# A two-layer vision transformer kernel: patches in 6 steps with a separate bias matmul, and expert inputs with features in rows

**Profiler page.** The page is one execution under the profiler, slowest core; times in us unless marked ns, Lnnn a source line. Parts: engine busy times, 40 slices in busy tenths (PEclk is TensorE's granted clock), DMA queues, the critical chain, the costliest instruction groups (busy, mean ns, idle before and its releaser), DMA issues. The chain is left out here.

```text
span 4979.0 us, 127158 instructions
## 1 busy us (share of the span) xinstructions
PE 4620.7 (93%) x41344; PEld 3756.8 (75%) x41344; DVE 3096.4 (62%) x7253; ACT 2408.9 (48%) x4414; POOL 1868.4 (38%) x2948
## 2 busy tenths in 40 slices
PE   5899999999999999999999999999999999999996
PEld 4677777777777777777777777777777777777774
DVE  4556666666666666666656656656666666666653
ACT  1444544544544544554554555445445455455452
POOL 2333443443433433433433433433333434333331
PEclk8899999999999999999999999999999999999997
DMA  3344444444544544544544544554444444444431
GB/s 65 67 87 89 86 86 88 88 85 87 89 84 86 89 85 86 88 87 84 89 87 85 89 87 84 89 88 80 88 90 81 88 89 84 87 89 86 86 80 41
DMA packets 504371, 419.97 MB, mean 84 GB/s; under 512 B 115646, under 2 KB 485445, under 8 KB 504318
## 3 DMA queue, kind: packets, MB, share of 16 engines
q1 hardware_dynamic: 468798, 337.86, 32.7%
q0 software_dynamic: 24576, 77.09, 12.7%
q10 hardware_dynamic: 10944, 4.33, 0.5%
HBM read 118.61 MB, written 21.80 MB: 28 GB/s over the span
## 5 line engine op out<-in xcount | busy, mean ns | idle before, releaser
L1185 DVE TENSOR_REDUCE mx<-ps 98x4 f32<-98x788 f32 (+2 forms) x1536 | 1288.1, 870 | 579.9 <-PE ps L695 575.8
L990 ACT ACTIVATE P<-ps 99x788 f32<-99x788 f32 (+2 forms) x1536 | 1082.2, 742 | 218.9 <-PE ps L722 195.2
L541 PE MATMUL ps<-w_s,xb 112*98 112x192 f32 x4096 | 774.2, 343 | 34.1 <-DVE xb L1268 33.7
L722 PE MATMUL ps<-Qs,Ks 99*99 99x197 bf16 (+2 forms) x6144 | 665.8, 245 | 134.9 <-DMA Qs<-mT 97.7
L695 PE MATMUL ps<-Ks,Qs 96*98 96x197 bf16 (+2 forms) x6144 | 738.2, 243 | 54.1 <-DVE mx L1185 30.8
L722 PEld LDWEIGHTS ps<-Qs,Ks 99*99 99x99 bf16 (+1 forms) x6144 | 534.5, 127 | 329.5 <-issue 205.9
L413 POOL CAST parts<-rest 128x396 bf16<-128x396 f32 x384 | 197.7, 515 | 1544.4 <-DVE rest L1178 1544.4
L541 PEld LDWEIGHTS ps<-w_s,xb 112*98 112x98 f32 x4096 | 721.7, 258 | 59.5 <-issue 53.3
L695 PEld LDWEIGHTS ps<-Ks,Qs 96*99 96x99 bf16 (+1 forms) x6144 | 550.9, 126 | 132.6 <-DVE mx L1185 80.5
L743 PE MATMUL ps<-P,V 128*32 128x197 f32 x12288 | 614.9, 318 | 37.6 <-POOL P L450 33.9
L980 ACT ACTIVATE O<-ps 128x197 f32<-128x197 f32 x768 | 258.2, 336 | 636.1 <-PE ps L743 626.6
(11 more groups left out here) (99 smaller groups left out, 6539.7 us busy)
## 6 DMA issues: line engine op xcount, KB each, us to landing
Qs<-parts SPq DMA_DIRECT2D x768, 99.0 KB, 3.3
Ks<-parts SPq DMA_DIRECT2D x768, 99.0 KB, 3.5
xb<-in_x POOLq DMA_DIRECT2D x384, 196.0 KB, 7.3
Qs<-parts SPq DMA_DIRECT2D x768, 49.5 KB, 2.7
Ks<-parts SPq DMA_DIRECT2D x768, 49.5 KB, 2.3
packed<-O SPq DMA_DIRECT2D x512, 74.2 KB, 2.7
spread<-inv_dram SPq DMA_DIRECT2D x512, 74.2 KB, 2.3
out<-outb SPq DMA_DIRECT2D x256, 73.5 KB
```

What stands on the lines that cost most here:

```text
L541: mm = pe.matmul(ps[0:HALF, 6 + b, a * D:(a + 1) * D], xb[:, b, 7 * a:7 * a + 7, q:q + PATCH * (GRID - 1) + 1:PATCH], w1_s[:, q, :], start ...
L722: mm = pe.matmul(ps[0:r, 2 * z + h // 2, c0 + lo:c0 + TOK], Ks[s][0:SR + PARTS, hd, tile_cols(2 * b + a)], Qs[s][0:SR + PARTS, hd, image_c ...
L990: nc.scalar.activation(dst, score_slot(z, ROWS[a], lo, TOK - lo), ACT.Exp, scale=SCALE).then_inc(exp_done[s].sem, 1)
L1185: dve.tensor_reduce(mx[0:ROWS[a], b, a, GH * g:GH * (g + 1)].rearrange("p (k h) -> p k h", k=2), score_slot(z, ROWS[a], 0, keys), AX_X, AL ...
```

**Starting point.**

| | before |
|---|---|
| time, median of 3 runs | 4968.14 us (4965.29 to 4977.56) |
| the profiled execution | 4980.65 us, span 4979.0 us |
| TensorE busy | 4620.7 us (93%) |
| VectorE busy | 3096.4 us (62%) |
| ScalarE busy | 2408.9 us (48%) |
| GpSimd busy | 1868.4 us (38%) |
| mean granted TensorE clock | 0.977 of full speed |

**Task.**

```python
h = einsum('bnd,de->bne', patchify(x), W1) + b1          # patch: 768 -> 192
h = gelu(layernorm(h) * ln_w + ln_b) @ W2 + b2
h = concat([cls_tok, h], axis=1)                         # 197 tokens
h = h + causal_attention(layernorm(h))                   # 12 heads of 16
xf = layernorm(h)
probs = softmax(xf @ Wg.T + bg)                          # 8 experts, the best 2 kept
combine = top2(probs)
hw = (einsum('td,erd->ter', xf, A) + ba) * combine[:, :, None]     # rank 16 each
delta = (einsum('ter,eor->to', hw, Bm) + combine @ bb) * 2
qkv = xf @ Wqkv.T + bqkv + delta
h = h + attention(qkv) @ Wproj.T + bproj
```

**Modification.**

- The patch matmul takes 6 steps of 128 rows. The image tile holds 48 rows of the three channels, 16 rows of the third channel shifted by 8 columns (a fourth load), and 64 rows that VectorE fills in three copies.
- The bias is cut into three bf16 parts and added by a bf16 matmul ahead of the steps.
- The image loads, 4 instead of 3 for an image, are issued at several places of GpSimd's order instead of one.
- The logits have matmuls of their own, 8 wide, and are read from PSUM. The experts' inputs come with features in rows from two 396 wide matmuls; the combining weights are turned, spread over the 128 rows by a matmul with a 0/1 matrix, and multiplied in by VectorE.
- At the start, the fills of the tiles go from VectorE to GpSimd.
- The order of work in the loop is rewritten on all engines; only its first lines on TensorE are shown.

```diff
             def patch(n, b, a, *held):
-                for q in range(QH):
-                    mm = pe.matmul(ps[0:HALF, 6 + b, a * D:(a + 1) * D],
-                                   xb[:, b, 7 * a:7 * a + 7, q:q + PATCH * (GRID - 1) + 1:PATCH],
-                                   w1_s[:, q, :], start=(q == 0), stop=(q == QH - 1))
+                dst = ps[0:HALF, 6 + b, a * D:(a + 1) * D]
+                pe.matmul(dst, ones_b[:, :], b1_s[:, :], start=True, stop=False)
+                for q in range(STEPS):
+                    mm = pe.matmul(dst, xb[:, b, 7 * a:7 * a + 7, q:q + PATCH * (GRID - 1) + 1:PATCH],
+                                   w1_s[:, q, :], start=False, stop=(q == STEPS - 1))
...
-            def gate(n, b, *held):
-                for a in range(2):
-                    dst = ps[0:TR, 6 + b, 256 * a:256 * a + ER + EXPERTS]
-                    pe.matmul(dst, nT2[0:FC, 0, cols], wgl_s[0:FC, 0, :], start=True, stop=False)
-                    mm = pe.matmul(dst, nT2[0:FC + 1, 1, cols], wgl_s[0:FC + 1, 1, :], start=False, stop=True)
+            def gate(n, *held):
+                for t in range(4):
+                    cols = slice(t * TR, (t + 1) * TR)
+                    dst = ps[0:TR, 6, t * EXPERTS:(t + 1) * EXPERTS]
+                    pe.matmul(dst, nT2[0:FC, 0, cols], wgl_s[0:FC, 0, ER:], start=True, stop=False)
+                    mm = pe.matmul(dst, nT2[0:FC + 1, 1, cols], wgl_s[0:FC + 1, 1, ER:], start=False, stop=True)
+            def expert_in(n, *held):
+                pe.matmul(ps[0:ER, 7, 0:PT], wgl_s[0:FC, 0, 0:ER], nT2[0:FC, 0, :], start=True, stop=False)
+                pe.matmul(ps[0:ER, 7, 0:PT], wgl_s[0:FC + 1, 1, 0:ER], nT2[0:FC + 1, 1, :],
+                          start=False, stop=True).then_inc(hA_mm.sem, 1)
+            def spread_comb(n, *held):
+                pe.wait_ge(combT_copied.sem, combT_copied.at(n, 1))
+                pe.matmul(ps[0:ER, 5, 0:PT], sel_s[:, :], combT[:, :], start=True, stop=True).then_inc(sel_mm.sem, 1)
...
+            def weigh(n):
+                dve.tensor_tensor(hwT[:, :], ps[0:ER, 5, 0:PT], hA[:, :], ALU.mult).then_inc(hw_done.sem, 1)
             def copy_x(n, b):
                 dve.wait_ge(x_in[b].sem, x_in[b].at(n, x_in[b].per))
-                dst = xb[SHIFT:SHIFT + XR, b, :, :].rearrange("p g (j q) -> p g j q", q=PATCH)[:, :, :, 0:QH]
-                src = xb[0:XR, b, :, :].rearrange("p g (j q) -> p g j q", q=PATCH)[:, :, :, QH:PATCH]
-                dve.tensor_copy(dst, src).then_inc(x_copied[b].sem, 1)
+                px = xb[:, b, :, :].rearrange("p g (j q) -> p g j q", q=PATCH)
+                dve.tensor_copy(px[64:96, :, :, 0:6], px[0:32, :, :, 6:12])
+                dve.tensor_copy(px[96:128, :, :, 0:4], px[0:32, :, :, 12:16])
+                dve.tensor_copy(px[96:128, :, :, 4:6], px[32:64, :, :, 6:8]).then_inc(x_copied[b].sem, 1)
...
 the TensorE body, first lines
-                if live(i2):
-                    patch(i2, 0, 1)
+                if live(i2):
+                    patch(i2, 0, 0, ((rest_done[1], i0, 3), (rest_done[0], i1, 3),))
                 if live(i_1):
                     av(1, i_1, 5, ...)
                 if live(i1):
                     pass2(0, i1, 0, 0, 0, ((max_done[0], i1, 11),))
                     pass2(0, i1, 0, 1, 1, ((max_done[0], i1, 12),))
                     turn_max(0, i1, 1, ((av_copied[1], i_1, 6), (mT_copied[0], i1, 1),))
+                if live(i2):
+                    patch(i2, 0, 1)
+                if live(i1):
+                    pass2(0, i1, 1, 0, 0, ((exp_done[0], i1, 1),))
+                    pass2(0, i1, 1, 1, 1, ((exp_done[0], i1, 2),))
                 if live(i2):
                     patch(i2, 1, 0, ((rest_done[1], i0, 2), (v_copied[0], i1, 2),))
-                    turn_h0(i2, 0)
-                if live(i1):
-                    pass2(0, i1, 1, 0, 0, ((exp_done[0], i1, 1),))
-                if live(i2):
-                    patch(i2, 1, 1)
-                if live(i1):
-                    pass2(0, i1, 1, 1, 1, ((exp_done[0], i1, 2),))
-                if live(i2):
-                    second(i2, 0)
-                if live(i1):
-                    av(0, i1, 0, ((av_copied[1], i_1, 5), (hwT_copied, i0, 2),))
+                if live(i1):
+                    av(0, i1, 0, ((av_copied[1], i_1, 5), (combT_copied, i0, 2),))
                     pass2(0, i1, 2, 0, 0, ((exp_done[0], i1, 3),))
...
 the GpSimd body, the image loads
-                if live(i3):
-                    load_x(i3, 0, 0)
-                    load_x(i3, 0, 1)
-                    load_x(i3, 0, 2)
-                if live(i2):
-                    rsqrt(0, i2, 0)
...
+                if live(i1):
+                    zero(i1, 1, 1)
                 if live(i3):
                     load_x(i3, 0, 0)
                     load_x(i3, 0, 1)
```

More of the change, by code:

```diff
@@ L45 @@
 XR = CHANNELS * PATCH
-SHIFT = 64
+STEPS = 6
 EXPERTS, RANK = 8, 16
@@ L102, in image_cols, with vit_tower @@
     return slice(2 * b * TR + lo, 2 * b * TR + hi)
-def vit_tower(nc, x, w1, w2, lnp, wqkv1, wo1, wgl, wqkv2, wlora, wo2, ident, identb, masks, marks, rank8, out):
+def vit_tower(nc, x, w1, b1, w2, lnp, wqkv1, wo1, wgl, wqkv2, wlora, wo2, ident, identb, masks, marks, rank8, sel, out):
     with ExitStack() as ctx:
@@ L116, in vit_tower @@
         ps = ctx.enter_context(nc.psum_tensor("ps", [128, 8, 512], F32))
-        w1_s = sb("w1_s", [SHIFT + XR, QH, D])
+        w1_s = sb("w1_s", [128, STEPS, D])
+        b1_s = sb("b1_s", [65, D], BF16)
+        ones_b = sb("ones_b", [65, HALF], BF16)
+        b1_f = sb("b1_f", [1, D])
+        b1_t = sb("b1_t", [1, 3, D], BF16)
         w2_s = sb("w2_s", [FC + 2, 2, D])
@@ L141, in vit_tower @@
         nT2 = sb("nT2", [FC + 1 + EXPERTS, 2, PT])
-        hw = sb("hw", [HALF + 1, 4, ER])
+        hA = sb("hA", [ER, PT])
+        combT = sb("combT", [1 + EXPERTS, PT])
+        sel_s = sb("sel_s", [1 + EXPERTS, ER])
         hwT = sb("hwT", [ER, PT])
@@ L182, in vit_tower @@
         weights_in = cnt("weights_in", 0)
-        bias_row = cnt("bias_row", 0)
+        b1_in = cnt("b1_in", 0)
+        b1_cut = cnt("b1_cut", 0)
+        ones_set = cnt("ones_set", 0)
         init_done = cnt("init_done", 0)
         wait_held = cnt("wait_held", 0)
-        x_in = [cnt(f"x_in{b}", CHANNELS * 16) for b in range(2)]
+        x_in = [cnt(f"x_in{b}", (CHANNELS + 1) * 16) for b in range(2)]
         x_copied = [cnt(f"x_copied{b}", 1) for b in range(2)]
@@ L226, in vit_tower @@
         n2T_copied = cnt("n2T_copied", 2)
-        gate_mm = cnt("gate_mm", 2)
-        gate_copied = cnt("gate_copied", 2)
+        gate_mm = cnt("gate_mm", 1)
+        hA_mm = cnt("hA_mm", 1)
+        hA_copied = cnt("hA_copied", 1)
+        combT_copied = cnt("combT_copied", 2)
+        sel_mm = cnt("sel_mm", 1)
         kept = cnt2("kept", 1)
@@ L393, in load_x @@
                     hold_wait(pool)
-                if c == 2 and not later(n):
-                    pool.wait_ge(bias_row.sem, 1)
                 img = x[bass.ds(pool.snap(2 * n + b), 1)].rearrange("o c (g p) w -> c (o p) g w", p=PATCH)
-                pool.dma_start(xb[PATCH * c:PATCH * (c + 1), b, :, :], img[c]).then_inc(x_in[b].sem, 16)
+                skip = QH if c == CHANNELS else 0
+                pool.dma_start(xb[PATCH * c:PATCH * (c + 1), b, :, 0:IMG - skip],
+                               img[min(c, 2), :, :, skip:IMG]).then_inc(x_in[b].sem, 16)
             def rsqrt(which, n, b):
@@ L459, in body @@
                 i3 = i + 3
+                if live(i0):
+                    cut_lo(1, i0, 2)
+                if live(i1):
+                    zero(i1, 0, 0)
+                    zero(i1, 0, 1)
+                    zero(i1, 1, 0)
+                if live(i2):
+                    rsqrt(0, i2, 0)
+                if live(i1):
+                    zero(i1, 1, 1)
                 if live(i3):
@@ L477, in body @@
                 if live(i1):
-                    zero(i1, 1, 1)
-                    zero(i1, 2, 0)
-                    zero(i1, 2, 1)
+                    zero(i1, 3, 1)
+                if live(i3):
+                    load_x(i3, 1, 1)
+                if live(i1):
+                    zero(i1, 4, 0)
                 if live(i2):
@@ L489, in body @@
                     zero(i1, 5, 1)
+                if live(i3):
+                    load_x(i3, 1, 2)
                 if live(i_1):
@@ L500, in body @@
                 if live(i2):
+                    cut_mid(0, i2, 0)
                     cut_lo(0, i2, 0)
+                if live(i3):
+                    load_x(i3, 0, 2)
+                if live(i2):
                     cut_mid(0, i2, 1)
@@ L509, in body @@
                     rsqrt(2, i1, 1)
+                if live(i3):
+                    load_x(i3, 0, 3)
                 if live(i2):
@@ L515, in body @@
                     cut_lo(1, i1, 0)
+                if live(i3):
+                    load_x(i3, 1, 3)
```

(167 more changed lines are left out.)

296 lines of the change are left out of this document (128 added, 168 removed).

**Forecast.** The prediction took TensorE to set the pace (busy 71.75 of 77.6 us in a pair's stretch). From 4968 us it took off 110, with 90 us of shed work and perhaps 20 us of waits, expecting 4855 us, range 4775 to 4930.

**After the run.** Change in run time: -0.55%.

The changed kernel takes 4945.85 us (median of 20 runs, 4905.71 to 4975.65) against 4972.83 us before (20 runs, 4965.29 to 4980.6). The ratio is 0.9945, with a 95% interval of 0.9929 to 0.996: about half a per cent faster, where 2.3% was forecast.

A forecast was written before the change was run, and what follows sets the result against it.

The forecast's parts named there:

- the first one: Whole kernel: what TensorE sheds should mostly come off the time, as long as the new order gives no wait back.
- both have room: VectorE copies half as much again (1 us a pair) and GpSimd issues 128 more loads; both were said to have room.
- The work shed: TensorE, patches and experts together: 1.4 us less work a pair, 90 us in 64 pairs.
- A half image: TensorE's patches: two steps fewer give 0.72 us, the bias takes back about 0.12; four a pair, minus 2.4 us.
- Eight gate matmuls: TensorE's experts: these go, minus 1.9 us; with the new matmuls and four transposes fewer, together plus 1 us a pair.
- The feared waits: Row of maxima and late image load ahead of expert choice: some 3 us more waiting a pair, about 5050 us; slower: 0.09.
- The warning: Row of maxima: its transfer stays as slow while about 2 us less patch work fills the gap before its use.
- the reason on the other side: Against the added waiting: the image loads no longer start in one bunch beside the transfer of the row of maxima.
- The wait for the shifted image copies: TensorE waited 33.7 us there; loads spread out and copied earlier should save perhaps 20 us of it.

**Why the prediction was wrong.**

The main cause: the new order has TensorE make the first attention scores of a pair's second attention 4.6 us sooner, and leaves VectorE's reciprocal of the previous pair's softmax sums ahead of the maximum of these scores, where it already stood. The sums land only about 1 us sooner, so VectorE now stands 427.0 us at such sums over the run (179.7 before), while scores lie ready behind it. TensorE cannot go on to the next scores without the maximum: it waits 159.5 us for such maxima (30.8 before) and then runs part of its work at the lower clock. With that reciprocal alone moved behind the first two maxima, the kernel took 4839.08 us instead of 4945.85: 107 us, or 2.2%, was lost to this one place. That the scores came sooner is read from the traces; no run put them back.

- The step that failed is the first one: that what TensorE sheds comes mostly off the time, as long as the new order gives no wait back. It was argued from shares of busy time, "both have room" was said of VectorE and GpSimd for the same reason, and the wait behind VectorE's reciprocal was put at nothing without a reason: it took 159.5 us of TensorE's time, before the price of the clock. VectorE had room on the average (60% busy) and none at the place that counts, since an engine that works in order and stands at a wait holds all that is behind it. The Trainium skill says the same of this engine in "TensorE: Matmul & The Clock Gate", section "Architectural detail: the array is 16× 32×32, not 1× 128×128": VectorE's queue is strictly first in, first out. The trace agrees: 6.72 us at the reciprocal, with a maximum behind it whose scores were there.
- The work shed is there, and was forecast somewhat too large. A half image went from 2.87 to 2.30 us, four to a pair: minus 2.3 us, where 2.4 were forecast. Eight gate matmuls of 0.24 us became eight of 0.17, two of 0.75 and 0.67, and one of 0.86; with four transposes of 0.1 us fewer that is plus 1.3 us, where plus 1.0 was forecast. Net 1.0 instead of 1.4 us a pair, about 60 us in 64 pairs.
- The clock was left out of the sum, and it nearly doubled the price of the wait. Over 49 pairs of the profiled executions, counted between starts of the reciprocal, a pair took 75.16 us before, 75.02 us after the change and 72.74 us with the reciprocal moved. TensorE was idle 3.83, 4.07 and 2.88 us of it, busy 71.33, 70.95 and 69.86 us, and the clock stood at half for 1.11, 2.72 and 0.21 us. Of the 2.28 us between the last two kernels, 1.19 are idle time and 1.09 are busy time, the same work with more of it at the lower clock. These two executions lie 136 us apart, and the medians 107, so the parts are of a loss larger than the typical one. In the changed kernel's trace, every stretch at the lower clock between 300 and 4780 us (38 of them) lies at the one long wait of its pair, 37 times for a maximum; before, 16 of 17 lay at the wait for the row of maxima.
- That the forecast of 4855 us lies only 16 us from the kernel with the reciprocal moved is in part luck. Against the kernel before, TensorE's idle time there fell by 0.95 us a pair, where the forecast had 20 us in all (0.3 us a pair), and the time at the lower clock fell by 0.90 us, where it had nothing; the work shed was smaller than forecast.
- The feared waits did not come. The warning was that the row of negated maxima, sent by a small transfer, would arrive as late as before with less patch work to cover it. The wait for it fell from 97.7 to 2.7 us, because the transfer landed 3.5 us after its issue instead of 9.1. VectorE's wait for the image loads fell from 129.5 to 19.9 us. The prediction had named the reason on the other side, that the image loads no longer start in one bunch beside that transfer; which part of the new order it was, no run separates. The mechanism of the warning (a late transfer, VectorE standing in order, TensorE behind it) was the right one, at another transfer.
- The wait for the shifted image copies, of which 20 us should have been saved, fell by 8 us (33.7 to 25.6). In both traces it is a single wait at the start, so loads spread out in the loop could not shorten it.
- The extra load has a share. With the fourth image load cut to 1/14 of its bytes, the kernel took 4902.91 us, 43 us less, VectorE stood 383.6 us at the sums instead of 427.0, and the wait for maxima was 133.2 us instead of 159.5. The load lengthens the wait; the reciprocal ahead of the maxima makes it.
- The reordering is not the villain as a whole. With the 6 steps put alone into the old order, the kernel took 5162.27 us, 3.9% more than before: less work on TensorE, and 181.6 us of waiting for the row of maxima, 328.2 us of VectorE waiting for image loads. The changed kernel, with the new order and the new expert part, has 2.7 and 19.9 us there, and one long new wait.

**What to carry to other kernels.**

When a full engine sheds work in a pipeline of engines that work in order, look in the new order for each instruction that waits for a transfer, and for what stands behind it. A small one (here 0.43 us) that waits in front of the critical one can be harmless as long as the critical one's input comes later, and costs up to its whole wait once that input comes sooner. Move what waits behind what is ready, on the engine that waits; issuing the sums' transfer ahead of others in SyncE's order held those back, and the kernel took 5182.17 us instead of 4945.85 (4.8% more). Price a repeated wait of TensorE with the clock that follows it: in the profiled executions about half of the loss was idle time and half was work at the lower clock.

**What the runs showed of the hardware that was not expected.**

The long wait of a pair went with the lower clock in some pairs and not in others: in the changed kernel in 38 of 59, with waits of 1.5 to 4.8 us; the other 21 waits were 1.2 to 1.8 us long. With the sums sent first, each of 57 waits of 5.5 us went with it. The 20 runs of this kernel scatter over 70 us, with clocks from 0.966 (4965.77 us) to 0.976 (4905.71 us), while the 20 runs of the kernel before stay within 16 us and the 4 with the reciprocal moved within 10 us.

Bytes of one queue lengthened the transfers of another. From the page of the changed kernel (packets, MB, share of the 16 engines' span that the packets took):

```profile
q1 hardware_dynamic: 468816, 337.76, 45.4%
q0 software_dynamic: 32768, 101.88, 12.3%
```

Before, the first queue (stacks, sums, spreads, stores) moved as much, 337.86 MB, in 32.7%. With the fourth image load cut to 1/14 the 337.76 MB took 36.9%, so in the new order the bytes of that one load make 8.5 of the 45.4 points. With the whole load issued in one bunch with the others, in the old order, they took 33.3%; how much of the difference is the spreading of the loads and how much SyncE's own new order was not separated. The spread loads themselves land sooner (196 KB in 4.7 us by the median instead of 7.3), and the key stacks of 49.5 KB later (4.2 us instead of 2.3).

The landing of one small transfer depends on its place in the pair: the sums of the second attention, 18.6 KB each time, landed 8.9 us after their issue before, 6.5 in the changed kernel, 5.6 with the fourth load cut, and 2.1 when they were issued ahead of the stacks (medians). The Trainium skill, "DMA: Bandwidth & Descriptors", section "Issuing engines are not separate DMA queues", has transfers from all issuing engines share the same 16 DMA engines. The trace agrees: 22.65 MB less in GpSimd's queue (101.88 to 79.23 MB) took SyncE's packets from 45.4% to 36.9%.
